# A decoder layer on one core: who splits the first sixteen weight pieces, and how GpSimd scales a piece

## What was changed

In steps -8 to -1 GpSimd makes the low part of both pieces, the even one first; VectorE makes even pieces only from piece 16 on. For every piece that GpSimd takes, in all steps, the scaling by 64 is a tensor-tensor product with a constant column broadcast along the row, in place of a tensor-scalar instruction. The constant takes a column of the table that was zero. The semaphore counts follow.

```diff
--- before.py
+++ after.py
@@ -910,10 +910,11 @@
 
                 def piece_low(i):
                     pool.wait_ge(high_done, i + 1)
-                    pool.wait_ge(low_even, i // 2 + 1)
-                    nc.gpsimd.tensor_scalar(raw(i), raw(i), W_UP, None, ALU.mult).then_inc(up_done, 1)
-                    pool.wait_ge(up_done, i // 2 + 1)
-                    nc.gpsimd.tensor_tensor(halves(i)[:, 1, :], raw(i), halves(i)[:, 0, :], ALU.subtract).then_inc(low_odd, 1)
+                    if i >= early:
+                        pool.wait_ge(low_even, i // 2 + 1)
+                    nc.gpsimd.tensor_tensor(raw(i), raw(i), cst[:, CONSTS + 3:CONSTS + 4].to_broadcast([P, PIECE]), ALU.mult).then_inc(up_done, 1)
+                    pool.wait_ge(up_done, i + 1 if i < early else early + (i - early) // 2 + 1)
+                    nc.gpsimd.tensor_tensor(halves(i)[:, 1, :], raw(i), halves(i)[:, 0, :], ALU.subtract).then_inc(low_odd if i % 2 else low_even, 1)
 
                 def gained_last():
                     nc.gpsimd.tensor_tensor(ug[:, :, :], ao2[:, :, :], gain_o[:, :].unsqueeze(1).to_broadcast([P, 2, C]), ALU.mult).then_inc(ug_done, 1)
@@ -926,6 +927,8 @@
                 rest_low(5)
                 for N in steps:
                     n, m = N + 1, N + AHEAD
+                    if piece(piece_at(N, 0)) and piece_at(N, 0) < early:
+                        piece_low(piece_at(N, 0))
                     if piece(piece_at(N, 1)):
                         piece_low(piece_at(N, 1))
                     if m == 3:
@@ -1182,6 +1185,8 @@
 
                 def piece_low(i):
                     dve.wait_ge(high_done, i + 1)
+                    if i == early:
+                        dve.wait_ge(low_even, early // 2)
                     nc.vector.scalar_tensor_tensor(out=halves(i)[:, 1, :], in0=raw(i), scalar=W_UP, in1=halves(i)[:, 0, :], op0=ALU.mult, op1=ALU.subtract).then_inc(low_even, 1)
 
                 for N in steps:
@@ -1202,7 +1207,7 @@
                         continue
                     if pair(n):
                         shifted(n)
-                    if piece(piece_at(N, 0)):
+                    if piece(piece_at(N, 0)) and piece_at(N, 0) >= early:
                         piece_low(piece_at(N, 0))
                     if pair(m):
                         query_low(2 * m)
@@ -1852,7 +1857,7 @@
     p, m = np.arange(P)[:, None], np.arange(P)[None, :]
     parts = [p == m, p >= 0 * m, p < m]
     c = np.concatenate([np.asarray(x, np.float32) for x in parts], axis=1)
-    values = np.tile(np.array([LN_EPS, 1e-6, -MAGIC, 0, 0, MAGIC, np.log(H_UP), 0], np.float32), (P, 1))
+    values = np.tile(np.array([LN_EPS, 1e-6, -MAGIC, W_UP, 0, MAGIC, np.log(H_UP), 0], np.float32), (P, 1))
 
     numbers = np.tile(np.concatenate([np.arange(NE), np.arange(NSLOT)]).astype(np.float32), (P, 1))
```

## What the kernel has to compute

```python
x = x + attn(layernorm(x), ...)                    # 16 heads of 16, ternary weights
x = x + xattn(layernorm(x), ctx, Wq, Wk, Wv, Wo, gq, gk)
x = x + ffn(layernorm(x), router_w, gate_w, up_w, down_w)

# xattn, 16 heads of 128, 32 batches of 64 tokens, all float32
q = rmsnorm((hidden @ Wq).reshape(B, Sq, H, D), gq)
k = rmsnorm((enc @ Wk).reshape(B, Skv, H, D), gk)
out = softmax(q @ k.T * D ** -0.5) @ v @ Wo

# ffn: 8 experts of 688, the best 2 for each token
g = einsum('th,efh->etf', xf, gate_w)
u = einsum('th,efh->etf', xf, up_w)
y = einsum('etf,ehf->eth', silu(g) * u, down_w)
out = einsum('te,eth->th', combine, y)
```

## Where the time went without the edit

| | |
|---|---|
| median of 3 runs | 855.89 us (855.74 to 856.21) |
| the profiled execution's own time | 858.77 us |
| its span | 856.9 us |
| busy: PE / VectorE (DVE) / ScalarE (ACT) / GpSimd (POOL) | 724.8 / 572.3 / 454.8 / 383.9 us |
| mean granted TensorE clock | 0.932 |

### Profiler output for the unedited kernel

The page is one execution under the profiler, slowest core; times in us unless marked ns, Lnnn a source line. Parts: engine busy times, 40 slices in busy tenths (PEclk is TensorE's granted clock), DMA queues, the critical chain, the costliest instruction groups (busy, mean ns, idle before and its releaser), DMA issues. The chain is left out here.

```text
span 856.9 us, 26920 instructions
## 1 busy us (share of the span) xinstructions
PE 724.8 (85%) x10796; PEld 523.9 (61%) x10796; DVE 572.3 (67%) x1060; ACT 454.8 (53%) x875; POOL 383.9 (45%) x446
## 2 busy tenths in 40 slices
PE   0499888887887999999998996989189999999993
PEld 0388777775433556656565665776147777777772
DVE  5768788763886889899989887867853333333330
ACT  0667777754774666666665764544113333333331
POOL 0112222322254555556655556630045666666753
PEclk9879999985997999999999998899589999999998
DMA  9312222311564767566757573619958888988883
GB/s 327 105 50 55 58 55 67 65 52 28 159 192 155 169 132 176 134 173 162 188 125 174 156 180 100 199 52 372 403 89 143 151 147 145 146 135 140 151 142 38
DMA packets 192471, 121.91 MB, mean 142 GB/s; under 512 B 140800, under 2 KB 172800, under 8 KB 192224
## 3 DMA queue, kind: packets, MB, share of 16 engines
q1 hardware_dynamic: 178928, 103.54, 49.9%
q0 software_dynamic: 7488, 9.32, 7.2%
q10 hardware_dynamic: 5936, 7.34, 2.5%
HBM read 61.04 MB, written 27.00 MB: 103 GB/s over the span
## 5 line engine op out<-in xcount | busy, mean ns | idle before, releaser
L1749 DVE SCALAR_TENSOR_TENSOR f_slot_work<-psu,f_slot_work 128x688 f32<-128x688 f32 x39 | 34.1, 874 | 108.8 <-PE psu L1820 108.8
L1345 PE MATMUL xbank_a<-arena,x_o 128*128 128x256 f16 x768 | 97.6, 278 | 4.6 <-DVE x_o L1152 2.6
L1345 PEld LDWEIGHTS xbank_a<-arena,x_o 128*128 128x128 f16 x768 | 74.0, 100 | 27.4 <-DVE x_o L1152 9.1
L1249 PE MATMUL xbank_qk<-arena 128*128 128x512 f16 x336 | 85.2, 391 | 5.6 <-PEq L188 4.3
L1567 POOL DMA_INDIRECT out_dram<-f_y,f_to x39 | 62.2, 1595 | 61.8 <-DMA out_dram<-f_y,f_to 48.0
L1836 PE MATMUL fbank<-arena,f_slot_work 128*128 x663 | 78.9, 273 | 2.6 <-DMA f_slot_work<-hid_hl 2.5
L914 POOL TENSOR_SCALAR arena<-arena 128x512 f32<-128x512 f32 x25 | 37.2, 1489 | 93.7 <-DVE cT L1185 93.7
L1820 PE MATMUL psg<-wgu,f_slot_work 128*128 x468 | 74.7, 309 | 1.9 <-DMA f_slot_work<-rows_in 1.6
L1820 PE MATMUL psu<-wgu,f_slot_work 128*128 x468 | 74.6, 309 | 0.0
L1836 PEld LDWEIGHTS fbank<-arena,f_slot_work 128*128 128x128 f16 x663 | 64.6, 98 | 13.7 <-issue 3.5
L1617 ACT CAST hid_hl<-f_slot_work 128x688 f16<-128x688 f32 x39 | 29.8, 765 | 77.3 <-DVE f_slot_work L1749 73.4
(11 more groups left out here) (285 smaller groups left out, 1703.6 us busy)
## 6 DMA issues: line engine op xcount, KB each, us to landing
arena<-in_wx SPq DMA_DIRECT2D x51, 256.0 KB, 2.9
wgu<-w_hl SPq DMA_DIRECT2D x2, 5504.0 KB, 25.6
ao<-key_norms SPq DMA_DIRECT2D x64, 128.0 KB, 3.4
w_hl<-cT SPq DMA_DIRECT2D x26, 256.0 KB, 2.1
w_hl<-x_pair SPq DMA_DIRECT2D x25, 256.0 KB, 2.2
ao<-in_wx SPq DMA_DIRECT2D x10, 256.0 KB, 3.1
w_hl<-ao SPq DMA_DIRECT2D x10, 256.0 KB, 2.1
x_sb<-in_x SPq DMA_DIRECT2D x4, 512.0 KB, 9.2
```

Source lines behind the costliest of these rows:

```text
L1249: last = nc.tensor.matmul(query_bank(h), wq[:, a, k, f:f + D2], hT[:, g, b * NCH + k, :], start=(j == 0), stop=(j == len(terms) - 1))
L1345: last = nc.tensor.matmul(acc[t // 2][:, (t % 2) * C:(t % 2 + 1) * C], o_hl[h % 2][:, a, at:at + P], wvo[:, b, e, :], start=(e == 0 and j ...
L1749: nc.vector.scalar_tensor_tensor(out=h3, in0=psu[:, :].rearrange("p (c n) -> p c n", c=2)[:, :, 0:FH], scalar=HID_UP / (H_UP * W_UP), in1= ...
```

## On the chip

The edit hardly moved the run time (-0.37%).

Measured side by side, 20 runs each, the kernel after takes 851.93 us (849.8 to 873.04) and the kernel before 856.21 us (852.99 to 860.52). The ratio, after to before, is 0.9963 (95% interval 0.9945 to 0.9981): 3.2 us faster, between 1.6 and 4.7. The ratio goes by the fast runs alone (the one of 873.04 us, at a granted clock of 0.863, is left out), and it is not the quotient of the two medians, which would be 0.9950.

A forecast was written before the change was run, and what follows sets the result against it. The prediction took a PE and ACT loop to bound the opening steps, with VectorE late in the first four; 1.3 to 2 us there plus 0 to 0.5 us in step eight made about 1.9 us off: 854.0 us, range 852.5 to 856.0.

The forecast's parts named there:

- Later GpSimd is off the path: Odd pieces after the opening steps: GpSimd's 0.45 us saved on each becomes idle time, so no gain.
- I count 1.3 to 2 us as won: First four opening steps of cross-attention: VectorE, late there, is relieved of 0.68 us a step; 1.3 to 2 us won.
- the 2.83 us that these steps lose: First four opening steps: they take 25.43 us instead of 4 x 5.65 = 22.60, carrying the first attention's last residual work.
- the undisturbed 5.65: Cross-attention's opening steps: 5.65 us from one even query product to the next, a PE and ACT loop with VectorE room.
- Both are done at about the same moment as before: Opening steps: GpSimd makes two pieces in 4.4 us, inside 5.65 us, so their saves start no later.
- the forecast's rival: Early steps: GpSimd becomes late, saves and loads slip, ACT's wait grows 2 us, kernel 857.0 us; chance of slower 0.09.
- 0 to 0.5 us: Eighth opening step: ACT's 4.32 us wait for a piece hangs on the transfer-issuing queue; gain 0 to 0.5 us.
- the first two terms: VectorE's relief in the first four opening steps, 1.3 to 2 us, and ACT's wait in step eight, 0 to 0.5 us.
- the term put at nothing: Later odd pieces: GpSimd is off the path, so 0.45 us saved on each becomes idle time.

## Looking back

### Why the prediction was right on the direction and short on the size

**The main cause.** The kernel got faster mainly because GpSimd scales the later odd pieces of the expert weights, from piece 17 on, in 1.04 us instead of 1.49 us. With that alone, and nothing changed in the first sixteen pieces, the kernel took 853.02 us against 856.01 us, ratio 0.996 (0.993 to 0.999), 3.4 us of it gone; the whole change measured 0.9963 (0.9945 to 0.9981), 3.2 us. The other parts alone gave no distinct gain in the total: the fast scaling on pieces 1 to 15 measured 0.9996 (0.997 to 1.0021), and the move of the even pieces to GpSimd with the slow scaling 0.999 (0.9955 to 1.0026). These intervals are wide, 4 to 6 us, so how the gain is split is read from stretches of single traces below.

**The step that failed: "Later GpSimd is off the path: 0.45 us saved for each of the other odd pieces becomes idle time."** It was read from GpSimd's idle time ahead of its quotients, and that part held nearly in full: this idle time rose from 18.8 to 29.8 us. But GpSimd's next instruction isn't the only one that follows a piece. The save of the odd piece, and the load of the next one behind it, are issued when the low part is done (in one step of the kernel before the subtraction ends at 346.47 us, the save is issued at 346.49 and the load at 346.90), so both start earlier. In the 22 middle steps of cross-attention ScalarE, which works in order, waits less for pieces to land (5.7 us before, 2.7 us after), and TensorE less for the transposed probabilities (7.3 and 4.4 us). This middle takes 226.42 us in the mean of three traces with the slow form on later pieces and 224.69 us in five with the fast form: 1.7 us, at the same granted clock (1.00) and with VectorE just as busy (202.3 and 202.2 us, before and after). In two steps of the tail GpSimd itself is the path: the softmax quotient that it writes next starts with no idle time behind the subtraction, and each of the two steps gave 0.46 to 0.47 us, 0.9 us together. The forecast had 0 for all of this, measured 2.6 us.

**"I count 1.3 to 2 us as won" in the first four of the eight opening steps, by taking the even pieces off VectorE: the direction right, the size too large.** They went from 25.43 to 24.46 us, 0.97 us. The estimate added up VectorE's freed time (4 x 0.68 us) against the 2.83 us that these steps lose, but the second of them keeps its 6.09 us, and the fourth still takes 7.07 us, 1.42 more than the undisturbed 5.65. What holds it there wasn't taken apart; the forecast had put a part of it down to the logarithms and the norm transpose. Nor does it take VectorE's relief to gain here: the fast scaling alone, with the even pieces left to VectorE, took 0.48 us off the same stretch, the move alone 0.94 us, both 0.97 us. The gains don't add, so the two remove in part the same loss.

**"Both are done at about the same moment as before", said of the two pieces of a step when GpSimd makes both low parts.** Near enough: the low part of piece 9, the odd one of the fifth step, is done 5.16 us after the step's query product before and 5.41 us after. It holds only with the fast scaling. With both pieces of a step on GpSimd and the slow scaling, 5.3 us of a 5.65 us step, ScalarE's waits for pieces 14 and 15 (the eighth step's) grew from 5.52 to 6.75 us, and the stretch behind the first five steps took 1.2 us more, which ate the 0.94 us won there. So the forecast's rival, GpSimd falling behind, was real, and the fast form is what kept it away.

**"0 to 0.5 us" for ScalarE's wait for a piece in the eighth step.** The two waits there sum to 5.52 us before and to 5.23 us in the kernel that has the first sixteen pieces as before, to 4.86 and 5.12 us in two traces of the change. By the means that is 0.4 us, inside what was forecast; with a spread of 0.3 us between like traces no more can be said.

**The sum.** 1.0 (first four steps), some 0.4 (eighth step), 1.7 (middle) and 0.9 (tail) make 4.0 us, inside the measured 1.6 to 4.7. The forecast's 1.9 us was made of the first two terms alone, about 1.65 and 0.25 at the middle of their ranges; these gave 1.4 us. The larger part of the gain came from the term put at nothing, so that the forecast's 1.9 us lies inside the measured interval too is in part luck. The 851.93 us measured is just below the forecast's range; 855.89 x 0.9963 = 852.7 us, the time before that it started from with the measured ratio, is inside it.

**What stays open.** In the eight traces the middle is shorter nearly by as much as TensorE waits less for the transposed probabilities (from 227.02 us with 7.3 us of wait to 223.62 us with 3.5). By which way an earlier load shortens that wait, through ScalarE's order or through transfers that no longer meet the transposes, wasn't taken apart. The even pieces of the last four of the eight opening steps showed no distinct gain: with them left to VectorE the kernel measured 0.9955 (0.9918 to 0.9993), and the whole change beside it 0.9949 (0.9916 to 0.9982).

### What to carry to other kernels

Idle time behind an instruction shows only that the same engine's next instruction won't start earlier. Before a saving is called off the path, follow everything that its semaphore releases, here a save, the load queued behind it, and the engine that waits in order for that load. And look at the steps of the tail by themselves, since an engine with slack in twenty steps can be the path in two. Where runs scatter by more than the effect, compare the same stretch in several traces: here two tail steps repeated to 0.01 us in nearly every kernel, while totals of one kernel spread over 17 us (848.72 to 865.89).

### What the runs showed of the hardware

- GpSimd's product of a 128x512 float32 tile with a broadcast column takes 1039 ns, the tensor-scalar form of the same product 1489 ns. The Trainium skill, in "GPSIMD Engine Reference", section 4.1, "Engine selection", calls GpSimd about twice as slow as VectorE in two-input work and roughly at line rate in one-input work. By that one would take the tensor-scalar form, with its one input tile; here the two-input form is the faster one, and the measurement decides.
- Some of VectorE's instructions end with GpSimd's and not by their own length. In the tail of the kernel before, VectorE's 128x8 scaling takes 0.62 us from 520.12 on and ends at 520.74, GpSimd's scaling ends at 520.71; where no GpSimd instruction overlaps it takes 0.17 us. Two 128x256 tensor-scalar instructions of step -7 took 1.26 us in the kernel before, ending 0.48 us after GpSimd's subtraction (231.66). With only the scaling made fast they took 0.78 us, ending 0.47 us after that subtraction (233.28), which there came sooner against them. So an earlier end of GpSimd's instruction can also shorten VectorE's. In the middle steps this is worth nothing: VectorE is busy there for 202.14 to 202.33 us in all eight traces. The Trainium skill, in "SBUF — State Buffer", section "Who interferes with whom", says that the two engines share a pair of ports that one instruction holds to its end while the other "fully blocks"; these rows agree with that.
- Around TensorE's idle stretch in step -1 (3.5 to 5.5 us) the granted clock fell to 1.2 GHz and stayed there for about 3.5, 7 or 10 us. Two kernels whose code is alike up to there had 10 and 3.5 us. From the logarithms to quotient 1 it took 17.11 to 17.21 us in the three traces with 10 us of it and 14.50 to 15.33 us in the other five, so this is worth up to 2.7 us from one execution to the next.
